# Routed experts of a mixture layer: a row count for each load rank, tokens as the moving operand, large and small experts in turn

## The edit

Four experts (the two shared and the two fullest routed ones) are computed on all tokens. The other six get 170, 128, 102, 86, 74 and 64 rows: two choices of 256 tokens leave the expert of load rank r at most 512/(r+1) rows. All experts now go through the same `first` and `second`, with the weights stationary and `tokens[e]` columns moving; the transposes of hidden rows are gone. The order of the experts is that of `SEQ`, where a column below 4 is an expert on all tokens. The split weights are held in a ring of 14 pieces, and the table `SPLITS` says at which hidden block of which expert each piece is split: on ScalarE between `silu` and `hidden_hi`, on VectorE between `product` and `hidden_lo`. The core of the diff:

```diff
-ND = NS + 3
+ND = NS + 2
 NC = NX - ND
+CAPS = [2 * ((2 * TOK // (r + 1) + 1) // 2) for r in range(NE - NC, NE)]
+WIDE = max(CAPS)
+OFFS = [sum(CAPS[:r]) for r in range(NC + 1)]
...
+RING = 2 * PIECES + 2
+SEQ = [0, 1, 9, 2, 8, 4, 7, 5, 6, 3]
+WIDE_AT = SEQ.index(ND)
+SPLITS = {0: {2: [(1, 0)], 3: [(1, 1)], 4: [(1, 2)], 5: [(1, 3)], 6: [(1, 4)], 7: [(1, 5)]},
+          1: {1: [(2, 0)], 2: [(2, 1)], 3: [(2, 2)], 4: [(2, 3)], 5: [(2, 4), (2, 5)], 6: [(3, 0)], 7: [(3, 1)]},
+          2: {0: [(3, 2)], 2: [(3, 3)], 4: [(3, 4)], 6: [(3, 5)]},
+          3: {0: [(4, 0)], 1: [(4, 1)], 2: [(4, 2)], 3: [(4, 3)], 4: [(4, 4)], 5: [(4, 5)], 6: [(5, 0)], 7: [(5, 1)]},
+          4: {0: [(5, 2)], 2: [(5, 3)], 4: [(5, 4)], 6: [(5, 5)]},
+          5: {0: [(6, 0)], 1: [(6, 1)], 2: [(6, 2)], 3: [(6, 3)], 4: [(6, 4)], 5: [(6, 5)], 6: [(7, 0)], 7: [(7, 1)]},
+          6: {0: [(7, 2)], 2: [(7, 3)], 4: [(7, 4)], 6: [(7, 5)]},
+          7: {0: [(8, 0)], 1: [(8, 1)], 3: [(8, 2)], 4: [(8, 3)], 6: [(8, 4)], 7: [(8, 5)]},
+          8: {0: [(9, 0)], 2: [(9, 1)], 4: [(9, 2)], 6: [(9, 3)]},
+          9: {0: [(9, 4)], 1: [(9, 5)]}}
...
+        place = sb("place", [P, TB, OFFS[NC]], F16)
+        placeT = sb("placeT", [P, NC + 1, TOK], F16)
         xnh = sb("xnh", [P, TB, D], F16)
         xnl = sb("xnl", [P, TB, D], F16)
-        xgh = sb("xgh", [P, DC, P], F16)
-        xgl = sb("xgl", [P, DC, P], F16)
-        csil = sb("csil", [P, 2, HH], F32)
-        ch = sb("ch", [P, 2, HH], F32)
-        chh = sb("chh", [P, HB, P], F16)
-        chl = sb("chl", [P, HB, P], F16)
-        yh = sb("yh", [P, D], F16)
-        yl = sb("yl", [P, D], F16)
-        used = 2 * (NC * TB * P + NC * TOK + 2 * TB * D + 2 * DC * P + 2 * HB * P + 2 * D) + 4 * 4 * HH
+        xgh = sb("xgh", [P, 2, DC, WIDE], F16)
+        xgl = sb("xgl", [P, 2, DC, WIDE], F16)
...
+        def slab(n):
+            n %= RING
+            if n < 2 * PIECES:
+                return wh[:, n // PIECES, n % PIECES], wl[:, n // PIECES, n % PIECES]
+            if n == 2 * PIECES:
+                return spare[:, 0], spare[:, 1]
+            return spare[:, 2], t2[:].rearrange("p c t -> p (c t)").bitcast(F16)
...
+            for e in range(NS, NX):
+                r = SEQ[e] - NS
+                routed = sp.value_load(order[0:1, r:r + 1], min_val=0, max_val=NE - 1)
+                for k in range(PIECES):
+                    sp.wait_ge(s_wlo, PIECES * e - PIECES + k + 1)
+                    load_piece(routed + NS, k)
...
+            def split_hi(e, k):
+                n = PIECES * e + k
+                f, j = divmod(n - RING, PIECES)
+                if n >= RING:
+                    act.wait_ge(s_H if j < 4 else s_h2, HB * f + HB)
                 act.wait_ge(s_wraw[k], 16 * e + 16)
-                nc.scalar.activation(wh[:, par, k], landing[k], ACT.Copy, scale=WSC).then_inc(s_whi, 1)
+                nc.scalar.activation(slab(n)[0], landing[k], ACT.Copy, scale=WSC).then_inc(s_whi, 1)
 
...
+            def rows_hi(e):
+                g = turn_of[e]
+                act.wait_ge(s_h2, HB * e + HB)
+                need(act, s_cs, TB * g)
+                for q, (lo, hi) in enumerate(spans(e)):
+                    last = nc.scalar.activation(yh[0:hi - lo, q], ps[0:hi - lo, 4 + q, :], ACT.Copy, scale=1.0 / WSC)
+                last.then_inc(s_yh, 1)
+            for e in range(NX):
                 for b in range(HB):
                     i = HB * e + b
-                    silu(i, b % 4)
+                    if b == 2 and e - 1 in turn_of:
+                        rows_hi(e - 1)
+                    silu(i, b % 4, tokens[e])
...
-                    if b == 2:
-                        need(act, s_h2, HB * e)
-                    if 2 <= b < HB - 1:
-                        split_hi(e + 1, 1 - par, b - 2)
-                    hidden_hi(i, b % 4)
-                    if (e, b) == (ND - 1, HB - 2):
-                        gathered_rows(0, 6, 7)
-                    if b == HB - 1:
-                        split_hi(e + 1, 1 - par, b - 2)
-
...
+                    if e + 1 in turn_of:
+                        if b == (6 if e == 1 else 2):
+                            gathered_rows(e + 1, 0)
+                        elif b == 3 and tokens[e + 1] > P:
+                            gathered_rows(e + 1, 1)
+                    for f, k in SPLITS[e].get(b, []):
+                        split_hi(f, k)
+                    hidden_hi(i, b % 4, tokens[e])
...
+            for e in range(NX):
                 for b in range(HB):
                     i = HB * e + b
-                    if e > 0 and b == 2:
+                    if b == 2 and e > 0:
+                        if e - 1 in turn_of:
+                            rows_lo_out(e - 1)
+                        else:
+                            combine(e - 1)
+                    if b == 7 and e - 1 in turn_of:
                         combine(e - 1)
-                    product(i, b % 4)
+                    product(i, b % 4, tokens[e])
                     if (e, b) in routing:
                         routing[e, b]()
-                    if 2 <= b < HB - 1:
-                        split_lo(e + 1, 1 - par, b - 2)
-                    hidden_lo(i, b % 4)
-                    if b == HB - 1:
-                        split_lo(e + 1, 1 - par, b - 2)
-
-            for e in range(ND):
-                expert(e, e % 2)
-
...
+                    for f, k in SPLITS[e].get(b, []):
+                        split_lo(f, k)
+                    hidden_lo(i, b % 4, tokens[e])
...
+                    for w, xt in ((0, xh), (1, xh), (0, xl)):
-                            last = mm(ps[:, b % 4, m * TOK:(m + 1) * TOK], w13(w, par, m)[:, c, b * P:(b + 1) * P],
-                                      xt[:, c], start=(c == 0 and w is wh and xt is xTh),
-                                      stop=(c == DC - 1 and xt is xTl))
+                            last = mm(ps[:, b % 4, m * TOK:m * TOK + n], w13(e, m, c, b)[w], xt[:, c, 0:n],
...
+            def second(e, b):
+
+                i = HB * e + b
                 if b == 0:
...
+                    if e - 1 in turn_of:
+                        pe.wait_ge(s_yl, turn_of[e - 1] + 1)
+                    else:
+                        need(pe, s_macc, TB * e)
...
+                for q, (lo, hi) in enumerate(spans(e)):
+                    for h, w in ((hh, 0), (hh, 1), (hl, 0)):
+                        last = mm(ps[0:hi - lo, 4 + q, :], h[:, b % 4, lo:hi], w2(e, b)[w],
+                                  start=(b == 0 and h is hh and w == 0), stop=(b == HB - 1 and h is hl))
+                    if b == HB - 1 and q == 0 and e not in turn_of:
...
+            def gather(e, step):
+                r, n = SEQ[e] - ND, tokens[e]
+                if step == 0:
+                    need(pe, s_macc, TB * (e - 2))
+                    if turn_of[e] == 0:
+                        pe.wait_ge(s_xnl, 1)
+                        pe.wait_ge(s_place, 1)
+                    else:
+                        pe.wait_ge(s_placed, 1)
+                else:
+                    pe.wait_ge(s_xgh, turn_of[e] + 1)
+                if n <= P:
+                    parts_of = [(6, xnh, range(DC)), (7, xnl, range(DC))]
...
+            def scatter(e):
+                r = SEQ[e] - ND
+                pe.wait_ge(s_yl, turn_of[e] + 1)
+                pe.wait_ge(s_placed, 1)
+                pe.wait_ge(s_macc, TB * e)
+                blocks = list(enumerate(spans(e)))
+                for b in range(TB):
+                    for t in (yh, yl):
+                        for q, (lo, hi) in blocks:
+                            last = mm(ps[:, 7 - b, :], placeT[0:hi - lo, r if q == 0 else NC, b * P:(b + 1) * P],
+                                      t[0:hi - lo, q], start=(t is yh and q == 0),
+                                      stop=(t is yl and q == len(blocks) - 1))
+                    last.then_inc(s_cs, 1)
+            def expert(e):
                 for b in range(2, HB + 2):
                     if b < HB:
+                        first(e, b)
+                    elif e < NX - 1:
+                        first(e + 1, b - HB)
                     if (e, b) in routing:
                         routing[e, b]()
+                    if e + 1 in turn_of:
+                        if b == (6 if e == 1 else 2):
+                            gather(e + 1, 0)
+                        elif b == 3 and tokens[e + 1] > P:
+                            gather(e + 1, 1)
+                    if b == 5 and e - 1 in turn_of:
+                        if e + 1 in turn_of:
+                            pe.wait_ge(s_xgl, turn_of[e + 1] + 1)
+                        scatter(e - 1)
+                    second(e, b - 2)
+            first(0, 0)
+            first(0, 1)
+            for e in range(NX):
+                expert(e)
```

(232 more changed lines are left out.)

84 lines of the change are left out of this document (21 added, 63 removed).

## The program it belongs to

```python
x = x + xattn(ctx, ctx, layernorm(x))        # 25,088 context rows
x = x + conv_mix(layernorm(x))               # 21 taps, two 512x512 matrices
xf = layernorm(x)                            # 256 x 512
shared = sum(ffn(xf, sw1[i], sw2[i], sw3[i]) for i in range(2))
rw, sel = top_k(xf @ router_w.T + expert_bias, 2)
rw = softmax(rw)
combine = einsum('tk,tke->te', rw, one_hot(sel, 8))
for e in range(8):                           # ffn: silu(x@w1.T) * (x@w3.T) @ w2.T, hidden 1024
    out += combine[:, e, None] * ffn(xf, w1[e], w2[e], w3[e])
x = x + out + shared
```

## The kernel as it stood

| | |
|---|---|
| median of 3 runs | 858.69 us (858.12 to 859.4) |
| profiled execution, its own time | 858.3 us |
| span of its profile | 856.6 us |
| TensorE matmul busy | 825.9 us (96%) |
| VectorE busy | 679.8 us (79%) |
| ScalarE busy | 490.0 us (57%) |
| mean granted TensorE clock | 0.99 |
| bytes moved by DMA | 199.81 MB, mean 233 GB/s |

### Its profile

One profiled execution on the slowest core, in us unless ns is written; L12 is line 12 of the kernel. 1 busy time (PEld: TensorE's weight loads), 2 busy tenths in 40 slices (PEclk: granted clock), 3 DMA queues, 4 the chain that ended last, 5 costly groups with the idle time before them and its releaser, 6 DMA issues.

```text
span 856.6 us, 12569 instructions
## 1 busy us (share of the span) xinstructions
PE 825.9 (96%) x4622; PEld 458.1 (53%) x4622; DVE 679.8 (79%) x996; ACT 490.0 (57%) x666; POOL 101.4 (12%) x128
## 2 busy tenths in 40 slices
PE   8999999999999999999999999895999999999997
PEld 7544444444444444444444444562777777755553
DVE  2988888788887888878878785798888667689993
ACT  2865665665656666566565562502755456578771
POOL 3998800000000000000000000071000000000000
PEclk9999999999999999999999999997999999999999
DMA  8898889788997888988888844402767456478930
GB/s 319 292 286 278 268 297 281 255 258 251 293 279 237 244 274 284 247 230 234 259 281 266 241 138 70 187 1 74 319 240 270 173 204 236 164 266 336 342 132 25
DMA packets 123702, 199.81 MB, mean 233 GB/s; under 512 B 106768, under 2 KB 106768, under 8 KB 108560
## 3 DMA queue, kind: packets, MB, share of 16 engines
q1 hardware_dynamic: 123664, 199.32, 72.0%
HBM read 173.08 MB, written 0.52 MB: 203 GB/s over the span
## 4 chain that ended last, share of the span: by engine, by line
PE 78%; DVE 12%; ACT 5%; issue 2%; DMA 1%; DVEq 0%; SPq 0%; POOL 0%; ACTq 0%
PE ps L1123 25%; PE ps L1093 25%; PE ps L1259 11%; PE ps L1275 6%; PE ps L1350 5%; PE ps L1367 3%; DVE t L874 3%; DVE cTl L717 2%; PE ps L1082 2%; DVE wl L826 1%; ACT prob L491 1%; DVE cNl L722 1%; DVE cm L728 1%; DMA wts<-wmats_dram 1%; ACT wh L555 1%
## 5 line engine op out<-in xcount | busy, mean ns | idle before, releaser
L826 DVE SCALAR_TENSOR_TENSOR wl<-wraw,wh 128x2048 f16<-128x2048 f32 (+1 forms) x63 | 134.9, 2154 | 26.9 <-ACT wh L555 26.8
L1123 PE MATMUL ps<-cNh,pTh 128*128 128x512 f16 x392 | 148.6, 379 | 0.1
L1123 PE MATMUL ps<-cNl,pTh 128*128 128x512 f16 x392 | 148.6, 379 | 0.0
L1123 PE MATMUL ps<-cNh,pTl 128*128 128x512 f16 x392 | 148.6, 379 | 0.0
L722 DVE TENSOR_TENSOR cNl<-rawN,cNh 128x1024 f16<-128x1024 f32 x112 | 122.0, 1090 | 0.1
L717 DVE TENSOR_TENSOR cTl<-rawT,cTh 128x896 f16<-128x896 f32 x112 | 118.5, 1101 | 4.2 <-ACT cTh L472 4.1
L485 ACT ACTIVATE alpha<-dm 128x1 f32<-128x1 f32 x56 | 11.4, 204 | 191.8 <-DVE dm L734 191.8
L555 ACT ACTIVATE wh<-wraw 128x2048 f16<-128x2048 f32 x60 | 113.3, 1904 | 11.9 <-PE ps L1123 10.0
L739 DVE TENSOR_TENSOR pl<-prob,ph 128x896 f16<-128x896 f32 x56 | 61.2, 1093 | 72.4 <-ACT prob L491 72.4
L476 ACT ACTIVATE cNh<-rawN 128x1024 f16<-128x1024 f32 x112 | 99.8, 943 | 0.9 <-PE ps L1123 0.9
L472 ACT ACTIVATE cTh<-rawT 128x896 f16<-128x896 f32 x112 | 99.8, 945 | 0.6 <-DMA rawT<-ctx_t_dram 0.6
(11 more groups left out here) (206 smaller groups left out, 1183.4 us busy)
## 6 DMA issues: line engine op xcount, KB each, us to landing
wraw<-wexp_dram SPq DMA_DIRECT2D x60, 1024.0 KB, 5.2
rawT<-ctx_t_dram SPq DMA_DIRECT2D x28, 1792.0 KB, 7.6
rawN<-ctx_nat_dram SPq DMA_DIRECT2D x28, 1792.0 KB, 11.6
land<-wmats_dram SPq DMA_DIRECT2D x8, 512.0 KB, 12.5
wts<-wmats_dram SPq DMA_DIRECT2D x2, 1024.0 KB, 8.9
pTh<-ph SPq DMA_TRANSPOSE x56, 3.3
pTl<-pl SPq DMA_TRANSPOSE x56, 3.4
rawN<-x_dram SPq DMA_DIRECT2D x2, 256.0 KB, 2.9
```

The lines of the kernel that those rows point to most:

```text
L826: last = V.scalar_tensor_tensor(wl[:, par, k, a:b], landing[k][:, a:b], WSC, wh[:, par, k, a:b], ALU.mult, ALU.subtract)
L1123: last = mm(psO[:, b, :], p[:, t, b * P:(b + 1) * P], k[:, par, t], start=(t == 0 and p is pTh and k is cNh), stop=(t == KT - 1 and p is pTl))
```

## On the chip

Run time went up by 2.9%.

The changed kernel takes 884.25 us (882.06 to 886.55, 4 runs) where the kernel before takes 858.92 us in the same comparison: 1.0289 times as long, 95% interval 1.0273 to 1.0304. It is 25.3 us slower. The span of its profile is 881.6 us.

What follows compares the result with a forecast made beforehand. TensorE was taken to bound the expert stage before the change, and a ScalarE-VectorE split chain the small experts after it. Terms -7 + 20 + 4 - 5 = +12 us gave 871 us, range 850 to 886.

Steps and rivals of the forecast that it cites:

- 5.3 us a loop: Small experts: ScalarE's 1.90 us, VectorE's 2.29 us and four narrow operations take 5.3 us for two blocks; TensorE needs 4.0.
- 7 on TensorE: Expert stage: TensorE's work falls from 247.4 to 240.5 us, 7 us less.
- 5 for a shorter end: End without transposes and scatter, and no change of scheme midway, give back about 5 us.
- +24 us of waits: Expert stage: 20 us lost in five small experts plus 4 us from `second` waiting for the previous expert's rows.
- the floor: Narrow matmuls: 56 ns each, as 128-column gather matmuls took, assumed to be the least for narrower ones too.
- +20 us for the splits in small experts: Five small experts lose 29 us to the longer chain beside TensorE; its lead hides perhaps 9, so 20 us stay.
- +4 us for the wait on the previous expert's rows: `second` waits for the previous expert's rows, adding about 4 us to the full experts that follow.
- 23.5 us each: Small expert: 21 us of split loop, brought to some 23.5 us by row copies and accumulation on the same engines.
- TensorE's lead: After a full expert TensorE is two blocks ahead, hiding perhaps 9 of the 29 us that five small experts lose.
- The other side of the forecast: Expert stage: narrow matmuls below 56 ns, lead hides most of the chain, 847 us; faster by over 0.2% had chance 0.25.

## Looking back

### Why the prediction was right in direction and wrong in size

The change was forecast to make the kernel 12 us slower, at 871 us, and it became 25.3 us slower, at 884.25 us.

**The main cause: the weight splits inside the small experts.** Both split operations of a piece stand in program order between the steps of the gated block, and so ScalarE's 1.90 us, VectorE's 2.29 us and four short operations run one after another, 4.83 us for two blocks. TensorE needs 2.9 us. With the splits inside the five small experts cut to 64 of 2048 columns, the rest of those weights left unsplit, the kernel took 856.4 us, 27.9 us less than the changed kernel, more than the whole loss. This step was foreseen, at 5.3 us a loop, and its direction holds. The serial order of the two splits is only part of it: with VectorE's half one hidden block later, and all the work done, the kernel took 875.9 us, 8.4 us less. How the rest divides between ScalarE's and VectorE's work was not isolated.

**The sum beside the traces.** From the first matmul of the expert stage to the last, the profiled executions show (us):

| kernel | stage | TensorE busy | idle | granted clock |
|---|---|---|---|---|
| before | 255.0 | 251.4 | 3.6 | 1.00 |
| changed | 279.4 | 243.5 | 35.9 | 0.97 |
| lo split a block later | 273.9 | 243.7 | 30.2 | 0.97 |
| row copies a block earlier | 273.9 | 246.3 | 27.6 | 0.96 |
| splits cut to 64 columns | 254.1 | 239.8 | 14.3 | 0.98 |
| splits cut and row copies earlier | 245.9 | 235.5 | 10.4 | 1.00 |

All but the first have the same 2439 matmuls. So the last row gives TensorE's work after the change, 235.5 us, and the change added up to -15.9 us of work, +32.3 us of idle time and +8.0 us of busy time at a low clock: +24.4 us. The forecast had -12 us (7 on TensorE, 5 for a shorter end), +24 us of waits and nothing for the clock. One execution stands behind each row, and the stage begins up to 3.4 us apart in them, so differences of a few us between rows are rough.

**The saving on TensorE was forecast at 7 us and is about 16.** The prediction took the 56 ns of a 128-column gather matmul as the floor for narrower ones. The timeline of the changed kernel has groups of four 74-column matmuls starting 0.135 us apart, 34 ns each, each with its own weight load:

```profile
729.34 0.30 PE L1248 MATMUL ps<-xgh,wh 128*128 128x74 f16 x4
729.48 0.30 PE L1248 MATMUL ps<-xgh,wl 128*128 128x74 f16 x4
729.61 0.30 PE L1248 MATMUL ps<-xgl,wh 128*128 128x74 f16 x4
```

A block of 24 takes 0.81 us with 64 or 74 columns, 0.93 us with 86 and 1.09 us with 102, where the floor would make it 1.34 us; over eight blocks of four experts that is some 14 us. The Trainium skill, on the page "TensorE: Matmul & The Clock Gate", section "Wait — 56ns, not 53.3ns?", gives N / 2.4 GHz plus about 2.5 ns between warm matmuls; an estimate from it is 33 ns for 74 columns, and the trace agrees with 34. This error changed little in the outcome, as TensorE is not what the small experts wait for: with all of them at 128 rows, some 14 us more TensorE work, the kernel took only 3.9 us longer.

**The step that failed is the size of the waits, and a term for the clock that was not there.** The sum had +20 us for the splits in small experts and +4 us for the wait on the previous expert's rows, 24 us. With both lessened the kernel took 850.0 us, 34.2 us less than the changed one. Term by term:

- The row copies were priced at 4 us, for full experts alone. With the copies a block earlier the kernel took 875.1 us, 9.2 us less, and TensorE was idle 8.3 us less. In this kernel the second product of an expert waits until the previous expert's rows have left the same PSUM banks, and the copy stands behind the splits of block 0 and, in four of the six experts concerned, of block 1.
- The splits were priced at 20 us. Cutting them took 21.6 us off TensorE's idle time, close to the forecast, and 3.7 us off its busy time, as the clock was higher; the kernel gained 27.9 us. The small experts were put at 23.5 us each, less 9 us for TensorE's lead (`first` works two blocks ahead of `second`), 108.5 us for five, and took 111.7 us from first matmul to first matmul: 38.4 us for the two that follow a full expert, and 73.3 us for the three in a row, where three times 23.5 is 70.5. The forecast counted four splits in each; the one with 128 rows holds six, and took 26.2 us.
- The fall of the clock was not in the sum, and cost 8.0 us.

**The fall of the clock.** Busy time of the changed kernel in three stretches (us, PE, PEld, DVE, ACT, POOL, granted clock, DMA share, GB/s), and the matmul that ended the gap:

```profile
795.00:800.00 5.00, 1.20 (x25) 1.05 (x22) 5.00 (x6) 3.78 (x8) 0.00 (x0) 0.85 0.38 115
800.00:805.00 5.00, 4.20 (x28) 3.14 (x29) 1.07 (x3) 0.47 (x2) 0.00 (x0) 0.50 0.81 331
805.00:810.00 5.00, 5.00 (x59) 3.71 (x58) 3.35 (x5) 4.52 (x7) 0.00 (x0) 0.96 0.00 0
```

```profile
800.80 0.59 PE L1266 MATMUL ps<-wh,hh 128*128 128x512 f16 x1 [4.60 <-DVE hl L998]
```

After 4.60 us without a matmul TensorE works at the lower of its two levels, 1.2 GHz, and a 512-column matmul takes 0.59 us instead of 0.38. The Trainium skill says on the same page, section "What's actually happening", that a clock gate set by how busy the array has been halves its clock; the trace agrees, with 0.50. Where both waits were shortened (850.0 us) the clock stayed at 1.00 through the whole stage. Less waiting did not always mean a higher clock: with the row copies alone a block earlier TensorE was idle 8.3 us less, and the mean clock was 0.96 and not 0.97.

**What stays open.** With both causes lessened TensorE is still idle for 10.4 us of the stage, 6.8 us more than before the change. Its longest gaps there are 2.4 us in the second shared expert, where a split now stands at block 1 ahead of VectorE's accumulation of the first one's result (0.7 us at that place before), 2.0 us in all in the third expert, and 2.5 us at the start of the last expert's second product, which follows a split. No run removed these.

**The other side of the forecast** had the saving on TensorE remain with the lead hiding most of the loop, at 847 us. The kernel without most splits in the small experts and with earlier row copies took 850.0 us, so that is about where the change would stand without these waits. But the lead did not hide the loop: the 74-row expert, which follows a full one, took 19.2 us with TensorE busy for 14.6 us.

### What to carry to other kernels

When TensorE's work per step shrinks, the helper operations that stand in program order in each step keep their length. Add up the loop that they form across two engines, and not each engine's busy share: VectorE was busy 78% and ScalarE 56%, and still they set the pace together. A piece of work that one engine hands to the other belongs a step later on the second engine (8.4 us here), and a copy that frees a PSUM bank belongs ahead of such work and not behind it (9.2 us here). And a wait is dearer than its length when the clock falls behind it: 8.0 us here on top of 32.3 us.

### What the runs showed of the hardware

A narrow matmul with a weight load of 128x128 before each starts every 34 ns at 74 columns and every 45 ns at 102, so the loads, shown as 98 ns each, did not set a floor at those widths. A gap of 3.9 us in TensorE's work was followed by a stretch at a granted clock of 0.50 in one run, and one of 4.6 us in another; in both the clock was back to 0.96 or 0.98 in the next stretch of 5 us. The length of one gap did not tell: in the changed kernel the clock also read 0.50 from 823 to 828 us, where the longest gap just before was 2.0 us, and stayed at 1.00 behind a gap of 2.4 us at 643 us. The same 2439 matmuls kept TensorE busy for 235.5 us at a clock of 1.00 and for 243.5 us at a mean of 0.97.
